# Decoder layer on eight cores: order of the prologue's loads, roundings and small products

**Profiler page.** One profiled execution on the slowest core, in us unless ns is written; L12 is line 12 of the kernel. 1 busy time (PEld: TensorE's weight loads), 2 busy tenths in 40 slices (PEclk: granted clock), 3 DMA queues, 4 the chain that ended last, 5 costly groups with the idle time before them and its releaser, 6 DMA issues. The chain is left out here.

```text
span 209.6 us, 3378 instructions; the slowest of 8 cores (200.7 to 209.6 us)
## 1 busy us (share of the span) xinstructions
PE 190.2 (91%) x1229; PEld 127.1 (61%) x1229; DVE 148.0 (71%) x268; ACT 108.9 (52%) x196; POOL 104.6 (50%) x87
## 2 busy tenths in 40 slices
PE   7658879999999989999999999998898889987994
PEld 7535649774464645655456453575796446566993
DVE  1667855477789997997988978829666887126324
ACT  2259583568797658457545254353222847850020
POOL 7312847166955976597587757652603691001000
PEclk9999975599999999999999999999999999999999
DMA  3994254244332666373684100000000000000000
GB/s 68 229 235 116 46 129 91 61 126 94 63 102 98 154 190 175 93 168 101 151 168 123 40 0 7 0 0 0 3 3 0 0 0 0 3 3 0 0 3 14
DMA packets 10957, 14.97 MB, mean 71 GB/s; under 512 B 4187, under 2 KB 5467, under 8 KB 10908
## 3 DMA queue, kind: packets, MB, share of 16 engines
q1 hardware_dynamic: 10940, 14.75, 29.2%
HBM read 8.36 MB, written 0.07 MB: 40 GB/s over the span
## 5 line engine op out<-in xcount | busy, mean ns | idle before, releaser
L1220 ACT ACTIVATE probs<-bank 128x512 f32<-128x512 f32 x64 | 37.5, 600 | 33.1 <-PE bank L578 32.5
L944 DVE TENSOR_REDUCE mneg<-bank 128x1 fp32r<-128x512 f32 x64 | 42.2, 673 | 13.8 <-PE bank L546 13.3
L1345 POOL TENSOR_TENSOR psums<-psums,probs 128x512 f32<-128x512 f32 x32 | 44.9, 1402 | 9.7 <-ACT probs L1220 7.9
L546 PE MATMUL bank<-khaux,qaux 96*128 96x512 f32 x64 | 29.8, 473 | 4.4 <-DVE mneg L944 2.5
L585 PE MATMUL bank<-probs,vst 128*64 128x512 f32 x128 | 31.0, 605 | 0.0
L577 PE MATMUL bank<-qaux,khaux 97*128 97x512 f32 x64 | 29.9, 467 | 1.0 <-ACT probs L1220 0.8
L1345 POOL TENSOR_TENSOR psums<-probs 128x512 f32<-128x512 f32 x16 | 20.4, 1276 | 15.8 <-ACT probs L1220 15.8
L639 PE MATMUL bank<-onesb 128*128 128x128 bf16 x354 | 25.2, 228 | 2.6 <-DVE onesb L853 1.1
L578 PE MATMUL bank<-qfull,klohi 128*128 128x512 f32 x64 | 26.9, 421 | 0.0
L546 PEld LDWEIGHTS bank<-khaux,qaux 96*128 96x128 f32 x64 | 19.7, 311 | 11.3 <-DVE mneg L944 5.5
L639 PEld LDWEIGHTS bank<-onesb 128*128 128x128 bf16 x354 | 22.4, 104 | 4.8 <-DVE onesb L853 1.1
(11 more groups left out here) (198 smaller groups left out, 295.5 us busy)
## 6 DMA issues: line engine op xcount, KB each, us to landing
qfull<-qhi SPq DMA_DIRECT2D x16, 128.0 KB, 2.4
qfull<-qlo SPq DMA_DIRECT2D x16, 128.0 KB, 2.4
warena<-in_w SPq DMA_DIRECT2D x4, 512.0 KB, 3.9
w2s<-in_w SPq DMA_DIRECT2D x4, 512.0 KB, 4.9
qaux<-qhi SPq DMA_DIRECT2D x15, 128.0 KB, 2.4
cossin<-in_cos_sin SPq DMA_DIRECT2D x1, 512.0 KB, 8.4
warena<-in_rest_w SPq DMA_DIRECT2D x1, 512.0 KB, 10.2
prepw<-in_prep_w SPq DMA_DIRECT2D x1, 512.0 KB, 13.8
```

The costliest lines, as they stand in the source:

```text
L546: nc.tensor.matmul(MAXB[t % 2][:], qaux[0:MROW, u].rearrange("k (q t) -> k t q", t=QT)[:, t], khaux[0:MROW, g], start=True, stop=True).the ...
L944: nc.vector.tensor_reduce(mneg[:, n % 2, t:t + 1], MAXB[t % 2][:], AX.X, ALU.max, negate=True).then_inc(a_mx, 1)
L1220: nc.scalar.activation(probs[:, n % 4, t], STB[t % 2][:], ACT.Exp, scale=HD ** -0.5).then_inc(a_exp, 1)
L1345: ins = nc.gpsimd.tensor_tensor(sums, probs[:, n % 4, 0] if t == 1 else sums, probs[:, n % 4, t], ALU.add)
```

**Starting point.**

| What | Value |
|---|---|
| Time, median of three | 207.0 us (206.12, 207.77, 207.0) |
| Span of the profiled execution, slowest core (core 3) | 209.6 us |
| Span of the other cores in it | 200.7 us (core 2) to 204.7 us (core 5) |
| Mean granted TensorE clock, core 3 and core 2 | 0.967 and 0.998 |
| TensorE busy over the span | 190.2 us (91%) |
| VectorE, ScalarE, GpSimd busy | 148.0, 108.9, 104.6 us |
| Core 3, 25 to 30 us: TensorE busy, clock | 2.73 of 5.00 us, 0.85 |
| Core 3, 30 to 40 us: clock | 0.50 |
| Core 3, 60 to 120 us: TensorE busy | 58.51 of 60.00 us |
| Copies of position rows issued / first maximum's product starts | 14.31 us / 19.07 us |

**Task.**

```python
x = x + attn(layernorm(x), Wq, Wk, Wv, Wo)            # 16 heads, 4 key/value heads, L = 512
x = x + xattn(layernorm(x), ctx_768, mask, W_q, W_k, W_v, W_o, b_o)   # context 32 x 96
x = x + ffn(layernorm(x), ...)                         # MSA of 16 heads, then 8 experts

# inside attn
q = q * cos + rotate_half(q) * sin
k = k * cos + rotate_half(k) * sin
attn = einsum(q, k) / sqrt(HD)
attn = softmax(attn + slopes[:, None, None] * (pos[None, :] - pos[:, None]))
# inside xattn: k = context @ W_k, v = context @ W_v
```

**Patch.**

1. The position rows for the keys are loaded right after the input and those for the queries after the first weights, each with its own semaphore. The query rows are now laid out as 64 rows of 512 and rounded by ScalarE in one copy; before, VectorE rounded them as 16 rows in two copies between its rotary steps.
2. The load of the later weights is split in two, with a semaphore for each half that ScalarE waits for separately. ScalarE rounds the last keys' position rows ahead of these weights.
3. GpSimd's low half of the later weights (128x768) follows the first low keys; before, it followed the second low keys. The second low keys now wait for the third rotary addition.
4. The cross-attention's eight products of context and weights (keys and values), formerly one entry in the second head's slot, come two at a time after each of the first head's four maxima products. The four warming products after each of these maxima are gone. The first value projection moves from the end of the first maxima into the first head's slot.
5. Fewer maxima of the second and third head are taken ahead of the first scores (table FEWER).
6. The first head's row of maxima goes through another PSUM bank, and its copy has another order of elements.

```diff
+FEWER = ((2, 2, 2, 3), (1, 1, 1, 1))
...
-    plan += [("sq", 0, t) for t in range(QT)] + [("v", 0), ("m", 0), ("sin", 2), ("lo1", 1), ("cos", 2), ("sq", 1, 0), ("add", 2), ("sq", 1, 1)]
+    for t in range(QT):
+        plan += [("sq", 0, t), ("kv", t)]
+    plan += [("m", 0), ("sin", 2), ("lo1", 1), ("cos", 2), ("sq", 1, 0), ("add", 2), ("sq", 1, 1)]
...
     put(0, 0, ("hi", 2), ("lo", 2))
-    put(0, 1, ("vout", 0), ("v", 1), ("swap", 3, 0))
-    put(0, 2, ("swap", 3, 1))
+    put(0, 1, ("v", 0), ("swap", 3, 0))
+    put(0, 2, ("swap", 3, 1), ("vout", 0), ("v", 1))
     put(0, 3, ("sin", 3), ("add", 3), ("vout", 1))
-    put(1, 0, ("hi", 3), ("prep", 0))
+    put(1, 0, ("hi", 3), ("blocks",))
...
-            while taken < min(QT * (v + 1) + t + 1 + AHEAD - (v < LATE) - ((v, t) == (0, QT - 1)), QT * H):
+            while taken < min(QT * (v + 1) + t + 1 + AHEAD - (FEWER[v][t] if v < LATE else 0), QT * H):
...
-        auxr = w2s[0:4 * KV].rearrange("p h d -> p (h d)")[:, 0:G * L].rearrange("p (h l) -> p h l", h=G)
+        auxr = w2s[0:AUX].rearrange("p h d -> p (h d)")[:, 0:L].bitcast(F32R)
...
+            sp.dma_start(auxk[AUX:MROW + 1], aux_k).then_inc(s_auxk_in, 16)
             sp.dma_start(idn, first_w[:, 0:P]).then_inc(s_idn, 16)
             sp.dma_start(w_first, first_w[:, P:]).then_inc(s_w[0], 16)
+            sp.dma_start(auxq, aux_q.rearrange("s r h l -> (s r h) l")).then_inc(s_auxq_in, 16)
             sp.dma_start(cossin[:], cos_sin).then_inc(s_const, 16)
-            sp.dma_start(auxk[AUX:MROW + 1], aux_k).then_inc(s_aux_in, 16)
-            sp.dma_start(auxq, aux_q.rearrange("s r h l -> (s r) h l")).then_inc(s_aux_in, 16)
-            sp.dma_start(w_rest, rest_w).then_inc(s_w[1], 16)
-            sp.dma_start(wvs[:], w_v).then_inc(s_wv, 16)
-            sp.dma_start(prepc[:], prep_ctx).then_inc(s_prep, 16)
-            sp.dma_start(prepw[:], prep_w).then_inc(s_prep, 16)
+            soon = (SOON - 2 * TURNED) * P
+            sp.dma_start(w_rest[:, 0:soon], rest_w[:, 0:soon]).then_inc(s_w[1], 16)
+            sp.dma_start(w_rest[:, soon:], rest_w[:, soon:]).then_inc(s_w[2], 16)
+            sp.dma_start(prepc[:], prep_ctx).then_inc(s_ctx, 16)
+            sp.dma_start(wvs[:], w_v).then_inc(s_ctx, 16)
+            sp.dma_start(prepw[:], prep_w).then_inc(s_prepw, 16)
...
-                sp.dma_start(qaux[AUX:AUX + 4, G * s:G * s + G].bitcast(F32), auxr[4 * g:4 * g + 4]).then_inc(a_qaux[s], 16)
+                sp.dma_start(qaux[AUX:AUX + 4, G * s:G * s + G].bitcast(F32), auxr[4 * G * g:4 * G * g + 4 * G].bitcast(F32)).then_inc(a_qaux[s], 16)
...
+            def cross_products(c):
+
+                if c == 0:
+                    pe.wait_ge(s_ctx, 32)
+                for n in range(2 * c, 2 * c + 2):
+                    ins = nc.tensor.matmul(ROWB[:, n * S2:(n + 1) * S2], (wkx, wvx)[n // XP][:, n % XP * P:(n % XP + 1) * P], ctxT,
+                                           start=True, stop=True)
+                if c == QT - 1:
+                    ins.then_inc(p_prep, 1)
...
                     nc.tensor.matmul(MAXB[t % 2][:], qaux[0:MROW, u].rearrange("k (q t) -> k t q", t=QT)[:, t], khaux[0:MROW, g],
                                      start=True, stop=True).then_inc(a_sq, 1)
-                    if n == 0:
-                        keep_warm(4, ROWB)
                     if (n, t) == (1, 1):
-                        keep_warm(8, STB[1])
+                        keep_warm(8, STB[0])
...
-            dve.wait_ge(s_aux_in, 32)
-            nc.vector.tensor_copy(auxr[:, 0:G // 2].bitcast(F32R), auxq[:, 0:G // 2])
...
-                    if i == 0:
-                        nc.vector.tensor_copy(auxr[:, G // 2:].bitcast(F32R), auxq[:, G // 2:]).then_inc(s_auxr, 1)
...
+            act.wait_ge(s_auxk_in, 16)
+            position_keys(range(0, 2))
+            act.wait_ge(s_w[0], 16)
+            nc.scalar.copy(whi[:, 0:2 * TURNED * P], w_first).then_inc(a_whi, 1)
+            act.wait_ge(s_auxq_in, 16)
+            nc.scalar.copy(auxr, auxq).then_inc(s_auxr, 1)
...
-            act.wait_ge(s_aux_in, 32)
-            position_keys(range(0, 2))
+            position_keys(range(2, KV))
             act.wait_ge(s_w[1], 16)
             nc.scalar.copy(whi[:, 2 * TURNED * P:SOON * P], w_rest[:, 0:(SOON - 2 * TURNED) * P]).then_inc(a_whi, 1)
+            act.wait_ge(s_w[2], 16)
             nc.scalar.copy(whi[:, SOON * P:], w_rest[:, (SOON - 2 * TURNED) * P:]).then_inc(a_whi, 1)
-            position_keys(range(2, KV))
...
-                    nc.scalar.copy(qaux[MROW:MROW + 1, n % SLOTS].rearrange("o (q t) -> o t q", t=QT),
-                                   ROWB[0:1, :].rearrange("o (t q) -> o t q", t=QT)).then_inc(a_mrow, 1)
+                    nc.scalar.copy(qaux[MROW:MROW + 1, n % SLOTS].rearrange("o (q t) -> o q t", t=QT),
+                                   STB[1][0:1, :].rearrange("o (t q) -> o q t", t=QT)).then_inc(a_mrow, 1)
...
+                        pool.wait_ge(a_qk, 3)
                     low_keys(pool, nc.gpsimd, e)
-                    if kind == "lo1":
-                        pool.wait_ge(a_lo[e[1]], 2)
+                    pool.wait_ge(a_lo[e[1]], 1 + (kind == "lo1"))
+                    if kind == "lo":
                         pool.wait_ge(a_whi, 3)
                         pool.wait_ge(a_wlo, 2)
                         nc.gpsimd.tensor_tensor(wlo[:, SOON * P:], w_rest[:, (SOON - 2 * TURNED) * P:], whi[:, SOON * P:].bitcast(F32),
```

More of the change, by code:

```diff
@@ L245, in decoder_kernel @@
         psums = sb("psums", [P, 4, L])
-        auxk, auxq = psums[:, 0], psums[0:4 * KV, 0:G]
+        auxk, auxq = psums[:, 0], psums[0:AUX, 0]
         rden, rlast = sb("rden", [P, L]), sb("rlast", [P, QT, 2])
@@ L303, in decoder_kernel @@
         s_x = [sem(f"s_x{half}") for half in range(2)]
-        s_const, s_aux_in, s_prep = sem("s_const"), sem("s_aux_in"), sem("s_prep")
-        s_w, s_idn = [sem(f"s_w{n}") for n in range(2)], sem("s_idn")
-        s_later, s_wv, s_wo = sem("s_later"), sem("s_wv"), sem("s_wo")
+        s_const, s_auxk_in, s_auxq_in = sem("s_const"), sem("s_auxk_in"), sem("s_auxq_in")
+        s_ctx, s_prepw = sem("s_ctx"), sem("s_prepw")
+        s_w, s_idn = [sem(f"s_w{n}") for n in range(3)], sem("s_idn")
+        s_later, s_wo = sem("s_later"), sem("s_wo")
         s_init, s_ones, s_own, s_pown, s_zero, s_idnr = sem("s_init"), sem("s_ones"), sem("s_own"), sem("s_pown"), sem("s_zero"), sem("s_idnr")
@@ L323, in decoder_kernel @@
         a_rc, a_norm, a_last, a_lastres = sem("a_rc"), sem("a_norm"), sem("a_last"), sem("a_lastres")
-        p_blk, p_done = sem("p_blk"), sem("p_done")
+        p_prep = sem("p_prep")
+        PRODUCTS, BLOCKED, PREPARED = 1, 2, 4
         x_tp, x_xT, x_s, x_exp, x_p = (sem(f"x_{n}") for n in ("tp", "xT", "s", "exp", "p"))
@@ L368, in low_keys @@
             ops.tensor_tensor(klohi[0:HD, kv], qk[rows, i % 2], high.bitcast(F32), ALU.subtract).then_inc(a_lo[i], 1)
-        N_PREP, N_LATER = 16 * 2, 16 * 10
+        N_LATER = 16 * 10
         LAST_EXP = QT * H
@@ L437, in large_piece @@
                 elif n == 4:
-                    sp.wait_ge(p_done, 2)
+                    sp.wait_ge(p_prep, PREPARED)
                     sp.dma_start(wm, w_msa).then_inc(s_later, 16)
@@ L470, in _, with prep @@
         def _(pe):
[L471 to L488, removed]
+            def cross_products(c):
[6 more added lines that the diff above has]
+                    ins.then_inc(p_prep, 1)
+            def prep(mb):
+                pe.wait_ge(s_prepw, 16)
+                pe.wait_ge(p_prep, BLOCKED)
+                for h in range(XP):
+                    nc.tensor.matmul(mb[:, h * 2 * S2:(h + 1) * 2 * S2], wqxT[:, h],
+                                     kblk[:, h].rearrange("p a s -> p (a s)"), start=True, stop=True)
+                for h in range(XP):
+                    rows = slice(2 * S2 * (h % 2), 2 * S2 * (h % 2) + 2 * S2)
+                    at = XH * S2 + (h // 2) * D
+                    ins = nc.tensor.matmul(mb[rows, at:at + D], vblk[:, h].rearrange("p a s -> p (a s)"), wox[:, h],
+                                           start=True, stop=True)
                 return ins
@@ L508, in attention @@
                 if kind == "prep":
-                    prep(e[1], take(e)).then_inc(a_misc[turn(e)[0]], 1)
+                    prep(take(e)).then_inc(a_misc[turn(e)[0]], 1)
+                elif kind == "kv":
+                    cross_products(e[1])
                 elif kind == "proj":
@@ L523, in attention @@
                     if i == 3:
-                        keep_warm(14, ROWB)
+                        keep_warm(14, MAXB[1])
                 elif kind == "v":
-                    pe.wait_ge(s_wv, 16)
+                    pe.wait_ge(s_ctx, 32)
                     pe.wait_ge(s_xnT, 1)
@@ L559, in attention @@
                     for t in range(QT):
```

(22 more changed lines are left out.)

**Predicted.** The prediction took TensorE to bound the kernel's middle, with the change acting ahead of it. Terms of 0.3 + 1.4 + 0.9 = 2.6 us, plus 0.4 for the clock, gave 207.0 - 3.0 = 204.0 us, range 201.0 to 206.9.

**Outcome.** Change in run time: +0.53%.

The change made the kernel half a per cent slower. Its median is 207.59 us against 206.51 us for the kernel before; the ratio is 1.0053, with a 95% interval of 1.0031 to 1.0075. I had forecast 204.0 us. The mean span of the eight cores tells the same: 203.9 us over the counted runs, against 203.0 to 203.2 us for the kernel before in the three later groups of runs, where the spans of its cores are on record. Ratios and mean spans leave out executions in which one die ran longer at a lower clock or which took over 1.5% more than the fastest of the same kernel. The profiled execution took 207.75 us, with a span of 206.0 us on its slowest core.

What follows compares the result with a forecast made beforehand.

Steps and rivals of the forecast that it cites:

- The context products leave the bound part, 0.9 us: Cross-attention products at 33.22 us, 1.11 us for five of eight at half clock, leave the TensorE-bound part: 0.9 us saved.
- The addition freed of GpSimd, 1.4 us: VectorE's addition at 24.20 us, beside GpSimd's subtraction, ends 1.6 us earlier once that moves, with next queries and maxima: 1.4 us.
- Position rows, 0.3 us: Before the first maximum at 19.07 us: row copies issued some 3 us earlier, same bytes queued ahead, so only 0.3 us.
- A shorter fall of the clock on the slowest core, 0.4 us: Slowest core, clock halved after about 25 us: a shorter fall may add up to 3 us; 0.4 counted, as idle gaps remain.
- The way to the other side: TensorE idles more from 20 to 25 us, clock falls earlier on more cores, costing 4 us against 2.6 saved: 208.4 us.

**Why the prediction was wrong.**

The main cause of the measured outcome is that the change took fewer maxima ahead, with the context products between the first maxima as the second cause. With the maxima alone taken ahead as before the ratio fell from 1.0053 to 0.9973; with the products and the warming alone back it rose to 1.0160; with all of these back it fell to 0.9884. By these ratios the other parts of the change, taken together, gain 1.2%, and these two give back 1.7%. For the first cause the intervals lie apart (1.0031 to 1.0075 against 0.9932 to 1.0015). For the second they overlap (0.9932 to 1.0015 against 0.9806 to 0.9962), the last ratio rests on four of six runs, and the mean spans of the cores are 203.0 against 201.8 us (202.2 us over all six): the second cause is likely, and its size is not shown.

Point by point:

- **Fewer maxima ahead: not weighed at all.** The sum had no term for this part. The third head's first maximum now stands behind VectorE's rotary steps, and TensorE has that head's third product ahead of the second head's scores. It waits 1.39 to 1.46 us there on all eight cores. The wait of 0.96 to 1.01 us for that head's queries, which five cores had before, is gone in exchange, so on these only some 0.4 us is net. Three cores also had a second fall of the clock at 30.5 to 32.2 us, right behind that wait, and none did with the maxima as before. The stage from the first maximum's product to the fifth head's first exponential was 34.5 us on average over the cores (median 34.2) with fewer maxima ahead, and 33.5 us (median 33.7) with them as before; the mean span fell by about as much, from 203.9 to 203.0 us.
- **The context products leave the bound part, 0.9 us: this step failed.** They stood in a bound part only to the smaller share. In the kernel before, on core 5, TensorE did them from 29.97 to 31.84 us while VectorE's addition ran from 30.08 to 31.79 us and the next head's row of maxima was still on its way; taking them away could start the next scores some 0.8 us sooner there, by my estimate. That this is near 0.9 is luck, for the row that I had sized the term by was cut off at the end of its window: it showed five of sixteen records, and all of them took 3.46 us at half clock on core 3 and 1.87 us at full clock on others, twice what I had counted. With the maxima ahead as before and the clock full, the stage took 32.5 us without them (one core) and 32.9 us with them: 0.3 us. With fewer maxima ahead even that is lost in TensorE's wait. In their new place they stretch the step from one maximum to the next from 0.69 to 0.80 us at full clock (four in 3.08 us instead of 2.74) and to 1.28 us at half clock. I had read busy TensorE as the limit in a stretch where VectorE and a copy were the limit most of the time.
- **The addition freed of GpSimd, 1.4 us: right in its mechanism, too large in its size.** The addition takes 0.68 us, as forecast. But I had read it on one core. In the kernel before it took 2.10 to 2.27 us on cores 1, 3, 4 and 5, and 0.68 to 0.89 us on the other four, where it began ahead of GpSimd's subtraction (cores 0, 2 and 7) or as that ended (core 6). GpSimd's move alone brought a ratio of 0.9971 (0.9938 to 1.0004), 0.6 us. On core 0 of the kernel before the addition began at 22.46 us and took 0.68 us, and the subtraction, which began at 22.55 us, took 2.28 instead of 1.82 us. The Trainium skill, page SBUF — State Buffer, section "SBUF: two separate sides", says that the port pair shared by the two engines is a lock held for a whole instruction by whichever starts first, if VectorE's has two inputs in SBUF and GpSimd's reads SBUF; the trace agrees in both directions. A second meeting had no term in the sum: on five cores of the kernel before the next rotary addition took 1.69 to 1.71 us behind a sum of exponentials that GpSimd had just begun (core 5: 30.08 and 29.97 us). In the changed kernel it begins 0.49 us ahead of that sum and takes 0.69 us on all eight cores; what this alone is worth no run tells.
- **Position rows, 0.3 us: right that they would hardly come sooner.** Issued some 4 us sooner (8.42 us instead of 12.61 us on core 1), they let the first maximum start at 17.32 us on average instead of 17.34 us. With the last 512 KB load issued behind them it started at 16.04 us, and the ratio was 0.9946. The Trainium skill, page DMA: Bandwidth & Descriptors, section "Queues, rings and completion order", says that each DMA engine consumes the descriptors of a ring in order; these runs agree.
- **A shorter fall of the clock on the slowest core, 0.4 us: the fall was not shorter, it moved.** The way to the other side that I had named, TensorE idling at 20 to 25 us for want of warming and the clock falling on more cores, came true in part: on all eight cores the clock went to half (1.2 GHz) between 18 and 22 us, for 3 to 10 us, where only core 6 had had that (three others fell at 25 to 29 us). But TensorE was busy for 5.4 to 5.9 of the 6.0 us from 18 to 24 us, so it did not idle in that stretch; and I had priced the fall at 4 us. It costs about 1 us of the stage: with more warming ahead of the first maximum the stage took 33.2 and 33.3 us on two cores of a die that kept the full clock, and 34.3 and 34.4 us on the two that did not. So it was luck that 208.4 us, the time I gave for this way, lay near the 207.6 measured; the range had ended at 206.9 us. With four warming products put back after each of these maxima six of eight cores kept the full clock, and with more warming ahead as well all but one; that gave a ratio of 0.9997, no better than the 0.9992 of more warming ahead alone, for the step between the maxima then takes 1.10 us even at full clock.

What stays open: the two profiled executions do not show the half per cent. Their mean spans are both 204.0 us, as the one of the kernel before had a core with an unusually long fall (209.6 us), and without that core the stage took 34.2 us on average there, against 34.5 us. Nor was each other part run alone: the new order of loads, the split of the later weights, the moved value product and the other PSUM bank are only known together. And between the end of this stage and the end of the kernel the changed kernel has one more fall of the clock (0.91 in a stretch of 20 us between 120 and 180 us) on seven cores, the kernel before on four, and the kernel with products and maxima back on five. The code there is the same. No run tells why it comes more often, or whether that is the chance of one profile.

**What to carry to other kernels.**

Work that stands in a gap of a busy engine costs little where it is; before moving it, look at what the other engines do at that moment and what the next instruction waits for. Where a list sets the order for all engines, moving a small entry changes which engine waits for which: read the new order for every engine, and run the parts of a change one by one and in pairs, because here undoing one of two parts alone made it worse (1.0160), undoing the other alone took the loss away (0.9973), and undoing both made it the fastest (0.9884). A collision or a fall of the clock that is read on the slowest core has to be looked for on the others, before it goes into the sum at full size.

**What the runs showed of the hardware.**

- A copy of 32 KB within SBUF, issued behind 2.8 MB of loads on the same queue, of which part was in by then, was held by what was left of them: issued 4.2 us sooner (core 1) it let the first maximum start no sooner, and behind 512 KB less the first maximum started 1.3 us sooner.
- With warming products between all the first maxima the granted clock fell on two of eight cores, after waits of 2.53 and 1.98 us, and stayed full on one that had waited 2.08 us; with more warming ahead instead it fell on cores that had waited 0.44 us or less. Neither the wait ahead nor the work between the maxima decides it alone. Nor does the profile's busy time tell it: with more warming ahead TensorE was busy for 5.58 us of 6.00 on a core at full clock and for 5.69 us on one at 0.67.
- When VectorE and GpSimd meet at two SBUF inputs, the later one pays, whichever it is: VectorE's addition of 0.68 us became 2.20 us, or GpSimd's subtraction of 1.82 us became 2.28 us.
